# An adding scatter in place of a combining pass, in a fused attention and mixture-of-experts layer

## The edit

- The list entries in DRAM are pairs: the token number and the token's weight for that expert (times the gate's gain). Each tile reads both, ScalarE multiplies the tile's result rows by the weights (`tile_scale`), and the scatter adds them to `acc_dram`. Every put waits until the one before has landed.
- `acc_dram` holds x after attention plus `bs2`, which GpSimd adds during attention (`add_bias`), and for elements 0 to 2 also the shared expert. `y_dram`, the read back and `combine` are gone.
- The shared expert runs for elements 0 to 2 ahead of the tiles and for 3 to 7 behind them, each with its rows of `acc_dram` loaded to one of three buffers. The products ahead of the tiles are interleaved more finely with the last element's routing.
- The expert weights are loaded by three large transfers from ScalarE's queue, two of them during the last attention steps, in place of sixteen from SyncE's.
- Tokens are laid out as `(p t)` in place of `(t p)`, so that a partition's rows are contiguous in DRAM.

```diff
-EARLY = 4
+EARLY = 3
+FIRST_W2 = 4
...
+        acc_dram = nc.dram_tensor("acc_dram", (TOKENS + P, D), F32, kind="Internal").ap()
...
+        xa = [xb[2], xb[0], xb[1]]
...
-        x_v = x.rearrange("b (t p) d -> b p t d", p=P)
+        x_v = x.rearrange("b (p t) d -> b p t d", t=TT)
...
+            def load_acc(n):
+                if n < EARLY:
+                    sp.wait_ge(x1_out, 16 * (n + 6))
+                elif n < 2 * EARLY:
+                    sp.wait_ge(acc_out[n - EARLY], 16)
+                else:
+                    sp.wait_ge(out_dma[n - EARLY], 16)
+                sp.dma_start(xa[n % 3][:], rows_of(acc_dram, n)).then_inc(acc_in[n % 3], 16)
...
-            load_experts(0, 3, 0)
+            load_acc(0)
+            load_acc(1)
             spread_sums(BATCH - 1, PAIRS - 1)
-
-            sp.wait_ge(pv_done, BATCH * STEPS)
-            load_acc(0, 1, 0)
-            load_acc(1, EARLY, 1)
-            load_experts(3, E, 1)
             load_shared(2)
...
             for i in range(XS):
                 sp.wait_ge(ys_out[i], 16 * TILES // XS)
-            for b in range(BATCH):
-                for c in range(2):
-                    sp.dma_start(yg[b][:, :, c, :], y_dram[...]).then_inc(yg_in[b], 16)
+            for n in range(EARLY, 2 * EARLY):
+                load_acc(n)
+            for n in range(EARLY):
+                sp.dma_start(out_v[n], rows_of(acc_dram, n)).then_inc(out_dma[n], 16)
...
+                        if w == 2 and t in T_BS and not first:
+                            add_bias(b - 1, T_BS.index(t))
...
+            def add_bias(b, t):
+                pool.wait_ge(b_xn, b * TT + TT)
+                mine = xb[b % 3][:, t, :]
+                nc.gpsimd.tensor_tensor(mine, mine, tgbs2[:], ALU.add).then_inc(bs_ok, 1)
...
             def tile_put(j):
-                pool.wait_ge(c_y, j + 1)
+                pool.wait_ge(c_ys, j + 1)
+                if j:
+                    pool.wait_ge(ys_out[(j - 1) % XS], 16 * ((j - 1) // XS + 1))
                 nc.gpsimd.indirect_dma_start(
-                    y_dram, bass.IndirectOffsetOnAxis(ap=id_i[:, j:j + 1], axis=0), ys[j % XS][:], None
-                    ).then_inc(ys_out[j % XS], 16)
+                    acc_dram, bass.IndirectOffsetOnAxis(ap=id_i[:, j:j + 1], axis=0), ys[j % XS][:], None,
+                    compute_op=ALU.add).then_inc(ys_out[j % XS], 16)
...
             for j in range(XS):
                 tile_get(j)
+            pool.wait_ge(x1_out, 16 * BATCH)
+            for n in range(EARLY):
+                pool.wait_ge(acc_out[n], 16)
...
+            def load_experts():
+                act.wait_ge(k_full, BATCH * PAIRS * KH)
+                act.wait_ge(v_full, BATCH * CC)
+                act.wait_ge(q_full, BATCH * PAIRS)
+                act.wait_ge(s_full, BATCH * STEPS - WIN)
+                act.dma_start(w1[:]..., w1T...).then_inc(w_in2[0], 16)
+                act.dma_start(w2[:, 0:FIRST_W2, :]..., w2T[0:FIRST_W2]...).then_inc(w_in2[0], 16)
...
+            def tile_scale(j):
+                act.wait_ge(c_y, j + 1)
+                if j >= XS:
+                    act.wait_ge(ys_out[j % XS], 16 * (j // XS))
+                nc.scalar.activation(ys[j % XS][:], ysum[j % 2][:], ACT.Copy, scale=wt[:, j:j + 1]).then_inc(c_ys, 1)
...
             def tile_ids():
                 dve.wait_ge(ids_T, 1)
...
+                ps = psW[bank_of("ids", 0, 0)]
+                nc.vector.tensor_copy(id_i[:], ps[:, 0:TILES]).then_inc(ids_ok, 1)
+                nc.vector.tensor_copy(wt[:], ps[:, TILES:2 * TILES]).then_inc(ids_ok, 1)
...
-            second_product(0)
+            second_product(0, 0)
+            second_product(0, 1)
             for t in range(TT):
                 out_product(BATCH - 1, t)
-            first_product(1)
+            second_product(0, 2)
+            second_product(0, 3)
+            first_product(1, 0)
             for c in range(DCH):
                 turn(BATCH - 1, c)
-            second_product(1)
+            first_product(1, 1)
             gate_product(BATCH - 1)
-            first_product(2)
+            first_product(1, 2)
+            first_product(1, 3)
             rank_product(BATCH - 1)
-            second_product(2)
-            for n in range(3, EARLY):
-                first_product(n)
-                second_product(n)
+            for t in range(TT):
+                second_product(1, t)
+            for n in range(2, EARLY):
+                ...
             pe.wait_ge(ids_in, 16)
```

More of the change, by code:

```diff
@@ L97, in flamingo_layer @@
         minus_half = sb("minus_half", [P, TT])
-        ids_i = sb("ids_i", [P, TOK_TILES, 2], I32)
-        pads_i = sb("pads_i", [P, 3, P], I32)
-        pads = sb("pads", [P, ROWS])
+        ids_i = sb("ids_i", [P, TOK_TILES], I32)
+        pads_i = sb("pads_i", [P, P], I32)
+        pads = sb("pads", [P, P, 2])
         zero_rows = sb("zero_rows", [P, D])
-        ids = sb("ids", [P, TOK_TILES, 2])
+        idw = sb("idw", [P, 2, TOK_TILES, 2])
         xb = [sb(f"xb{i}", [P, TT, D]) for i in range(3)]
@@ L168, in flamingo_layer @@
         upper = slice(REST, 2 * REST)
-        q2 = [[sb_a(f"q2_{i}{e}", [P, 2, NQ], F32R) for e in range(2)] for i in range(2)]
-        k2 = [[sb_a(f"k2_{i}{e}", [P, 2, NC], F32R) for e in range(2)] for i in range(2)]
+        k2, q2 = [], []
+        for i in range(2):
+            k2.append([sb_a(f"k2_{i}{e}", [P, 2, NC], F32R) for e in range(2)])
+            q2.append([sb_a(f"q2_{i}{e}", [P, 2, NQ], F32R) for e in range(2)])
         mhalf = sb_a("mhalf", [P, 2, KH, TT])
@@ L191, in flamingo_layer @@
         sT = [sb(f"sT{i}", [P, DCH, NQ]) for i in range(2)]
-        w12 = sb("w12", [P, E, DCH * FF + FC * D])
+        w1 = sb("w1", [P, E, DCH * FF])
+        w2 = sb("w2", [P, E, FC * D])
         b1r = sb("b1r", [P, E, FF])
-        acc = sb("acc", [P, TOK_TILES, D])
+        b2r = sb("b2r", [P, E, D])
         hT = sb("hT", [P, FC, NQ])
-        b2r = sb("b2r", [P, E, D])
         xs = [sb(f"xs{i}", [P, D]) for i in range(XS)]
@@ L200, in flamingo_layer @@
         hidT = sb("hidT", [P, FC, P])
+        ysum = [sb(f"ysum{i}", [P, D]) for i in range(2)]
         ys = [sb(f"ys{i}", [P, D]) for i in range(XS)]
@@ L216, in flamingo_layer @@
         tile_e_i = sb("tile_e_i", [P, TILES], I32)
-        ids_row = sb("ids_row", [P, P])
-        id_f = sb("id_f", [P, TILES])
+        ids_row = sb("ids_row", [P, 2 * P])
         id_i = sb("id_i", [P, TILES], U32)
[L220 to L224, removed]
+        wt = sb("wt", [P, TILES])
+        xa = [xb[2], xb[0], xb[1]]
         bank = [ctx.enter_context(nc.psum_tensor(f"bank{i}", [P, 512], F32)) for i in range(6)]
@@ L266, in flamingo_layer, with rows_of @@
             sem("tables_ok"), sem("ids_ok"))
-        f1_full, h_sb, f2_full, f2_read, acc_ok, acc_bs = (
-            sem("f1_full"), sem("h_sb"), sem("f2_full"), sem("f2_read"), sem("acc_ok"), sem("acc_bs"))
+        acc_out = [sem(f"acc_out{i}") for i in range(EARLY)]
+        f1_full, h_sb, f2_full, acc_ok, bs_ok = (
+            sem("f1_full"), sem("h_sb"), sem("f2_full"), sem("acc_ok"), sem("bs_ok"))
         xs_in, ys_out = [sem(f"xs_in{i}") for i in range(XS)], [sem(f"ys_out{i}") for i in range(XS)]
[L270 to L273, removed]
-        x_v = x.rearrange("b (t p) d -> b p t d", p=P)
-        out_v = out.rearrange("b (t p) d -> b p t d", p=P)
+        c_xt, c_xt_sb, c_f1, c_hid, c_ht, c_ht_sb, c_f2, c_y, c_ys = (
+            sem("c_xt"), sem("c_xt_sb"), sem("c_f1"), sem("c_hid"), sem("c_ht"), sem("c_ht_sb"), sem("c_f2"), sem("c_y"),
+            sem("c_ys"))
+        out_dma = [sem(f"out_dma{i}") for i in range(BATCH)]
+        x_v = x.rearrange("b (p t) d -> b p t d", t=TT)
+        out_v = out.rearrange("b (p t) d -> b p t d", t=TT)
+        def rows_of(dram, b):
+            return dram[b * NQ:b * NQ + NQ, :].rearrange("(p t) d -> p t d", t=TT)
         N_W, N_SMALL = 8, 6
@@ L337, in _ @@
             sp.dma_start(xb[1][:], x_v[1]).then_inc(x_in[1], 16)
-            sp.wait_ge(ids_const, 4)
+            sp.wait_ge(ids_const, 5)
             sp.wait_ge(b_const, 4)
-            sp.dma_start(ids_dram[:, 0].rearrange("(p i) -> p i", p=P), pads[:]).then_inc(pads_out, 16)
+            for r in range(0, ROWS, P):
+                n = min(P, ROWS - r)
+                sp.dma_start(ids_dram.rearrange("(r c) a -> r (c a)", c=P)[r:r + n, :],
+                             pads[0:n, :, :].rearrange("p c a -> p (c a)")).then_inc(pads_out, 16)
             sp.dma_start(xn2_dram[TOKENS:, :], zero_rows[:]).then_inc(zero_out, 16)
+            sp.dma_start(acc_dram[TOKENS:, :], zero_rows[:]).then_inc(zero_out, 16)
             def x_load(b):
@@ L371, in load_shared, with store_acc @@
                 sp.dma_start(sT[n % 2][:], xn2T_dram[n]).then_inc(sT_in[n % 2], 16)
[L373 to L376, removed]
+            def load_acc(n):
[6 more added lines that the diff above has]
```

(172 more changed lines are left out.)

119 lines of the change are left out of this document (34 added, 85 removed).

## What the kernel has to compute

```python
x = x + tanh(g_xattn) * xattn(layernorm(x), ctx)          # 8 heads of 64, 1024 keys
xf = layernorm(x).reshape(-1, 256)                        # 4096 tokens
scores = softmax(xf @ gate_w.T)
topk_w, topk_idx = top_k(scores, 2); topk_w /= topk_w.sum(-1)
comb = zeros((T, 8)).at[arange(T)[:, None], topk_idx].set(topk_w)
h = relu(einsum('td,efd->tef', xf, w1) + b1)
eo = einsum('tef,egf->teg', h, w2) + b2
y = einsum('te,teg->tg', comb, eo) + relu(xf @ ws1.T + bs1) @ ws2.T + bs2
x = x + tanh(g_ffn) * y
```

## The kernel as it stood

| What | us |
| --- | --- |
| median of 3 runs | 1620.53 (1620.01 to 1621.76) |
| profiled execution, its own time | 1612.06 |
| its span | 1610.3 |
| TensorE busy with matmuls | 1488.0 (92%) |
| GpSimd busy | 985.7 (61%) |
| VectorE busy | 1008.4 (63%) |
| ScalarE busy | 846.5 (53%) |
| TensorE busy from 1130 to 1160 (30 us) | 16.66 |
| TensorE busy from 1160 to 1200 (40 us) | 38.69 |
| TensorE busy from 1300 to 1400 (100 us) | 100.00 |
| TensorE busy from 1520 to 1560 (40 us) | 31.57 |

### Profiler output for the unedited kernel

One profiled execution on the slowest core, in us unless ns is written; L12 is line 12 of the kernel. 1 busy time (PEld: TensorE's weight loads), 2 busy tenths in 40 slices (PEclk: granted clock), 3 DMA queues, 4 the chain that ended last, 5 costly groups with the idle time before them and its releaser, 6 DMA issues.

```text
span 1610.3 us, 21633 instructions
## 1 busy us (share of the span) xinstructions
PE 1488.0 (92%) x6137; PEld 1094.0 (68%) x6137; DVE 1008.4 (63%) x1828; ACT 846.5 (53%) x1566; POOL 985.7 (61%) x845
## 2 busy tenths in 40 slices
PE   4999999999999999999999999999687999999978
PEld 2677767766776777777676777767464777777745
DVE  6787788778777788877877777686141222222244
ACT  2777667657666866765676576577211222222211
POOL 3578567667776767777686677768312666544300
PEclk8999999999999999999999999999798999999999
DMA  4122113112211311311131131112961222221173
GB/s 131 27 60 60 27 44 95 40 27 75 64 28 40 99 34 33 86 53 27 47 92 40 27 86 41 27 46 80 275 228 39 65 65 64 66 65 64 53 235 114
DMA packets 78591, 115.53 MB, mean 72 GB/s; under 512 B 19844, under 2 KB 54148, under 8 KB 78224
## 3 DMA queue, kind: packets, MB, share of 16 engines
q1 hardware_dynamic: 67632, 90.74, 19.5%
q0 software_dynamic: 8992, 18.96, 3.8%
q10 hardware_dynamic: 1856, 4.47, 1.1%
HBM read 62.18 MB, written 26.65 MB: 55 GB/s over the span
## 4 chain that ended last, share of the span: by engine, by line
POOL 33%; PE 32%; issue 25%; DVE 6%; DMA 2%; ACT 1%; POOLq 0%; SPq 0%; DVEq 0%; ACTq 0%
POOL p_lo L486 28%; PE bank L1466 8%; PE bank L1484 8%; PE psMS L1424 3%; POOL ids_dram L498 3%; PE bank L1415 3%; PE bank L1475 2%; DVE mhalf L935 2%; DMA dens<-denp 1%; PE bank L1458 1%; PE bank L1301 1%; PE psMS L1275 1%; POOL oT L479 1%; PE bank L1240 1%; PE bank L1302 1%
## 5 line engine op out<-in xcount | busy, mean ns | idle before, releaser
L486 POOL TENSOR_TENSOR p_lo<-probs,p_hi 128x512 fp32r<-128x512 f32 x512 | 662.5, 1307 | 320.8 <-ACT p_hi L643 315.1
L641 ACT ACTIVATE probs<-bank 128x512 f32<-128x512 f32 x512 | 307.5, 601 | 221.3 <-PE bank L1302 211.4
L935 DVE TENSOR_REDUCE mhalf<-psMS 128x1 f32<-128x512 f32 x512 | 346.9, 684 | 106.5 <-PE psMS L1275 99.7
L643 ACT ACTIVATE p_hi<-bank 128x512 fp32r<-128x512 f32 x512 | 305.1, 596 | 0.0
L1301 PE MATMUL bank<-q,k 128*128 128x512 f32 x512 | 230.1, 449 | 35.5 <-DVE q L945 35.0
L1275 PE MATMUL psMS<-k,q 128*128 128x512 f32 x512 | 207.5, 407 | 4.4 <-DVE k L916 2.2
L1315 PE MATMUL bank<-p_hi,v_hi 128*128 128x512 f32 x512 | 205.2, 401 | 2.4 <-POOL p_lo L486 2.0
L1317 PE MATMUL bank<-p_lo,v_hi 128*128 128x512 f32 x512 | 204.5, 399 | 0.0
L1302 PE MATMUL bank<-q,k 128*128 128x512 f32 x512 | 204.0, 399 | 0.0
L1316 PE MATMUL bank<-p_hi,v_lo 128*128 128x512 f32 x512 | 202.8, 396 | 0.0
L1301 PEld LDWEIGHTS bank<-q,k 128*128 128x128 f32 x512 | 97.5, 190 | 83.4 <-DVE q L945 54.5
(11 more groups left out here) (191 smaller groups left out, 2243.2 us busy)
## 6 DMA issues: line engine op xcount, KB each, us to landing
k<-k SPq DMA_DIRECT2D x64, 256.0 KB, 3.7
q<-q SPq DMA_DIRECT2D x64, 128.0 KB, 2.3
denp<-rden_dram SPq DMA_DIRECT2D x64, 128.0 KB, 2.8
w<-y_dram SPq DMA_DIRECT2D x16, 512.0 KB, 8.8
xb<-in_x SPq DMA_DIRECT2D x8, 512.0 KB, 4.2
x_dram<-xb SPq DMA_DIRECT2D x8, 512.0 KB, 3.7
xn_dram<-xn SPq DMA_DIRECT2D x8, 512.0 KB, 5.0
xn2T_dram<-xn2T SPq DMA_DIRECT2D x8, 512.0 KB, 2.8
```

What stands on the lines that cost most here:

```text
L486: nc.gpsimd.tensor_tensor(p_lo[:, n % NP, :], probs[:, n % NB, :], p_hi[:, n % NP, :].bitcast(F32), ALU.subtract).then_inc(p_lo_ok, 1)
L641: nc.scalar.activation(probs[:, n % NB, :], psS[n % 2], ACT.Exp, scale=SCALE).then_inc(exp_done, 1)
L643: nc.scalar.activation(p_hi[:, n % NP, :], psS[n % 2], ACT.Exp, scale=SCALE).then_inc(p_hi_ok, 1)
L935: nc.vector.reduce_max(mhalf[:, h % 2, half, t:t + 1], psM[j % 2], AX.X).then_inc(mx_done, 1)
```

## Measured

The edit cost 2.1% of the run time.

The changed kernel took 1655.7 us in the median (1646.09 to 1657.27, 4 runs) against 1620.27 us for the kernel before: a ratio of 1.0208, 95% interval 1.0167 to 1.0249. It is slower, by about 2%. Measured once more, beside some of the experiments, it gave a ratio of 1.0195 (1.0154 to 1.0237). One of the five executions of the kernel with two accumulators took 5227.65 us; it is in that kernel's median but left out of its ratio.

The account below looks back on a forecast made before the run. After attention, a chain of waits and then TensorE were taken as the bound. From 1620.5 us, 21 us came off for the earlier tiles, and 5 and 2 us were added: about 1606 us, with 1588 to 1655 holding it 8 times in 10.

Parts of the forecast that it names:

- The way to the other side: Tile stage: adding scatter lands only after 4.8 us, puts set the pace, 50 us added, 1656 us; slower overall: chance 0.34.
- The earlier start: Ahead of the tiles: output product, gate and rank products, and ids come sooner, so tiles start some 21 us sooner.
- a shorter way behind it: Between attention and tiles: gate and rank products behind less shared work, about 5 us; ids' wait and arithmetic gone, about 6 us.
- The fifth shared element, net 5 us: Behind the tiles: one more shared element, 14.8 us, against about 10 us of TensorE idle time there; net 5 us added.
- Four bias additions on GpSimd, 2 us: Inside attention: four bias additions per element move to GpSimd, which often ends the chain there; about 2 us added.
- Scaling on ScalarE fits beside its work: Tile stage: ScalarE's scaling fits beside its other work; no time added in the sum.
- the put's term: Tile stage: each put's wait for a landing of 3.0 to 3.8 us is hidden under a 4.10 us tile; nothing added.

Follow-up runs that it names:

- late weights: The changed kernel with all expert weight and bias transfers issued only after the last normalisation factors have landed: 1635.57 us, ratio 1.0149 to the kernel before.

## Review

### Why the prediction was wrong

Forecast were 1606 us and a likely gain; the kernel took 1655.7 us, 2% more than before.

**The main cause.** The put of each tile, a scatter that adds 128 rows to `acc_dram`, waits until the one before has landed, because both may add to the same rows. An adding put landed after 3.8 us, and 0.7 to 0.8 us more passed until the next was issued; TensorE needs 4.10 us for a tile. So puts followed each other every 4.60 us in the median and 4.72 us on average, the tile stage grew from 300.4 to 331.6 us, and TensorE stood idle 10.90 us behind it for the last puts. With a plain scatter that leaves the addition out, under the same wait (landing 2.4 us), the stage took 302.7 us and the kernel 1602.34 us, 0.994 of the kernel before. With the adding scatter into two accumulators in turn, so that a put waits for the last but one only (the merging of the two left out), the stage took 302.4 us and the kernel 1601.94 us, 0.993, while each put still landed after 3.8 us. The cause is the landing and the wait together, neither alone.

**The step that failed.** The prediction held the put's wait to be free: "my estimate for one that also reads its destination is 3.0 to 3.8 us, under the 4.10 us of a tile, so hidden." The landing time, which no row of the kernel before showed, came out at the upper end of that estimate. It was compared with the wrong thing: a chain in which each transfer waits for the landing of the last has the period landing plus the time until the next is issued, 4.6 us and more. The trace of before held no such chain, and I took the gap for zero. The way to the other side that was named (puts set the pace, 50 us, 1656 us) is what happened in kind: the puts cost some 46 us of the profiled span (29 us in the tile stage, 17 us behind it, against the runs without their wait). It was given a landing of 4.8 us, where 3.8 us was enough. That its 1656 us met the measured 1655.7 us is luck in part, as it counted on tiles 21 us earlier, and they were 10 us earlier.

The Trainium skill, "DMA: Bandwidth & Descriptors", section "Rules for kernel authors", says that an accumulating DMA reads its destination and writes it later, that nothing holds the bytes in between, and that one has to wait for the earlier DMA's semaphore. No run here took that wait away on one accumulator. The Trainium skill, "DMA: Bandwidth & Descriptors", section "Anatomy of one DMA — SWDGE (gpsimd) path", puts the fixed part of a DMA at about 2.0 us, mostly completion. By its fit a plain put of 128 KB would land after 2.3 us, an estimate; the trace has 2.4 us. The adding put's 3.8 us are this case's measurement.

**The earlier start.** Forecast: attention's last output product 10 us sooner, since the weights leave the queue of the small transfers, and 11 us from a shorter way behind it, together 21 us. Measured: the output products ended at 1181.55 against 1173.90 us, 7.7 us later; from there to the first expert product it took 43.4 against 61.0 us, 17.6 us shorter. Net 10.0 us. The second part was right in its direction and larger than forecast, and which of its terms was too small is not shown. The first had the wrong sign: in the other three executions with this order of loads the output products ended 0.5 to 2.8 us later than before, too. The weights left the queue but not the DMA engines, which moved 311 GB/s from 1130 to 1160 us: the three small transfers that turn sums into factors took 28.7 us in all, against 20.0 us in the kernel before, where weights and small transfers shared a queue, and 10.5 us when the weights were issued behind them. And issuing from ScalarE held ScalarE, 7.29 us in the last attention steps and 16.3 us after them. Of the 18 us that late weights saved in the small transfers only 3 reached the tiles, as ScalarE issued them for 26.5 us just when it had to turn the last rows. With two accumulators, late weights took 0.9895 of the time of the kernel before when ScalarE issued them, and 0.9829 when SyncE did; where that gain arose is not shown, as the long issues then held SyncE and a store that the chain waits for.

**The fifth shared element, net 5 us.** Right: without the slow puts the part behind the tiles was 79.2 us against 75.0, 4.2 us more. With them it was 96.5 us.

**Four bias additions on GpSimd, 2 us.** Not seen: the first small transfer of the last but one pair was issued at 1117.7 against 1117.2 us, and such starts differ by some us between executions of one kernel. That of the last pair started 3.9 us later than before (1141.66 against 1137.73 us). In the chain GpSimd stands still for 6.02 us there, behind ScalarE's long issue; but the same start came at 1139.3 us in the second profile of the changed kernel and at 1135.4 us with the plain scatter, both with the same issue, so how much attention loses by it stays open.

**Scaling on ScalarE fits beside its work.** Right: with the put's wait out of the way the tiles ran every 4.10 us, with the scaling in place.

The sum without the put's term was close, and that too is luck in part: the kernel with two accumulators, its merging left out, took 0.993 of the time of the kernel before, 1609 us on its 1620.5, where 1606 had been forecast. But its tiles started 17.0 us earlier and not 21: attention's last output product came 0.7 us later, where 10 us sooner had been forecast, and the way behind it was 17.7 us shorter, not 11.

### What to carry to other kernels

Where each transfer must wait for the landing of the one before, its period is the landing time plus the time until the next is issued, and this period has to be under the stage's work. Here four buffers hid an excess of 0.5 to 0.6 us per tile for some 25 tiles only. Writing to two destinations in turn gives each transfer twice the time; what merging them costs was not measured. A large transfer can also cost the engine that issues it: it is to be put where that engine has nothing urgent, and behind small transfers that a chain waits for. Here a queue of its own did not keep the weights from slowing them (28.7 us against 10.5 us). And where a view names what ended a wait, it is worth asking which tile it belongs to: here the scaling that it named was of a tile some three later.

### What the runs showed of the hardware

- An indirect scatter of 128 rows of 1 KB with an addition kept GpSimd 1.59 us and landed after 3.8 us (median), against 0.98 us and 2.4 us for the plain one in the otherwise same kernel.
- From 1240 to 1540 us GpSimd's queue moved 17.57 MB both with the plain scatter and with the adding one into two accumulators; its packets were 6432 and took 17.7% of the DMA engines' time with the plain one, and 13248 and 35.6% with the adding one.
- Between the landing of a put and the issue of the next that waited for it 0.7 to 0.8 us passed; behind a result of a computing engine on which it waited it was about 0.3 us.
- Issuing a 2 MB transfer right behind a 4 MB one held the issuing engine for 4.9 to 7.3 us, and the next 2 MB right behind both for 13.9 to 14.5 us, on ScalarE and SyncE alike; the 4 MB transfer ahead of them was issued in 0.4 us. The reason was not tested.
- A transfer of 2 to 4 KB took 6.2 to 11.3 us while weights were arriving, though they were on another queue, and 1.4 to 2.5 us with no weights under way. In the kernel before one of 2 KB took 14.58 us with weights on the same queue.
